# A two-layer decoder on one core: the order of loads, small transfers and projections at the start of an attention

**Profile.** How to read it: one execution, slowest core, us unless ns; L and a number is a source line. 1 busy time by engine, 2 the same in 40 slices (tenths; PEclk the granted TensorE clock), 3 DMA queues, 4 the chain that set the end, 5 groups by cost and what they waited for, 6 DMA issues and landing times. The chain is left out here.

```text
span 803.4 us, 12775 instructions
## 1 busy us (share of the span) xinstructions
PE 670.0 (83%) x4418; PEld 528.4 (66%) x4454; DVE 451.0 (56%) x979; ACT 279.9 (35%) x639; POOL 185.5 (23%) x222
## 2 busy tenths in 40 slices
PE   8346997867668899999999998877988799999993
PEld 7223564454545788898898887644555588888882
DVE  1221568577676655465464466533463367777777
ACT  4204343765142615262263152312344332222220
POOL 4200001121010404151152042430010123343421
PEclk9755999788779999999999999965998989999998
DMA  5988420010000001011020000694411001111101
GB/s 174 207 286 265 79 43 2 0 34 1 0 1 1 3 28 41 1 38 33 1 75 0 0 1 2 144 236 133 80 42 41 1 2 59 39 49 49 39 20 52
DMA packets 36893, 46.24 MB, mean 58 GB/s; under 512 B 4336, under 2 KB 28784, under 8 KB 36848
## 3 DMA queue, kind: packets, MB, share of 16 engines
q1 hardware_dynamic: 36848, 45.65, 21.2%
HBM read 31.81 MB, written 13.63 MB: 57 GB/s over the span
## 5 line engine op out<-in xcount | busy, mean ns | idle before, releaser
L1537 DVE TENSOR_REDUCE nmx<-pS 128x4 f32<-128x1024 f32 (+1 forms) x48 | 58.7, 1224 | 106.3 <-PE pS L518 106.3
L1278 ACT ACTIVATE pbuf<-pTO 128x1024 f32<-128x1024 f32 x48 | 49.1, 1023 | 112.8 <-PE pTO L538 112.8
L1128 POOL TENSOR_TENSOR pbuf<-pbuf,rinv 128x512 f32<-128x512 f32 x48 | 49.9, 1040 | 150.2 <-DVE rinv L1580 150.2
L1268 ACT ACTIVATE pbuf<-pS,nmax 128x128 f32<-128x128 f32 (+1 forms) x128 | 52.3, 417 | 92.5 <-DVE nmax L1574 92.4
L1134 POOL TENSOR_TENSOR rstd<-veps,mhalf 128x2 f32<-128x2 f32 x24 | 16.7, 697 | 278.2 <-DVE veps L1602 278.0
L1377 ACT ACTIVATE sg<-pS 128x512 f32<-128x512 f32 x34 | 20.3, 597 | 106.3 <-PE pTO L731 54.2
L918 PEld LDWEIGHTS pG<-wr,hid 128*128 128x128 f32 x408 | 53.2, 191 | 5.0 <-issue 2.5
L1953 DVE SCALAR_TENSOR_TENSOR X<-pG,cwe,X 128x256 f32<-128x256 f32 x136 | 56.2, 476 | 0.0
L918 PE MATMUL pG<-wr,hid 128*128 128x256 f32 x408 | 54.4, 283 | 2.2 <-DVE X L1953 2.2
L871 PE MATMUL pG<-stk,qr 128*128 128x512 f32 x192 | 51.5, 407 | 5.3 <-DVE prT L1756 3.2
L731 PE MATMUL pS<-XTr,wr 128*128 128x512 f32 x204 | 55.5, 409 | 0.0
(11 more groups left out here) (202 smaller groups left out, 1415.0 us busy)
## 6 DMA issues: line engine op xcount, KB each, us to landing
stk<-qk_stacks SPq DMA_DIRECT2D x64, 192.0 KB, 4.5
wqkv<-in_wexp SPq DMA_DIRECT2D x17, 384.0 KB, 3.0
qk_stacks<-kr SPq DMA_DIRECT2D x8, 512.0 KB, 8.4
qk_stacks<-qr SPq DMA_DIRECT2D x8, 512.0 KB, 9.2
ww<-in_wwide SPq DMA_DIRECT2D x8, 512.0 KB, 3.6
qk_stacks<-kr SPq DMA_DIRECT2D x8, 256.0 KB, 7.7
qk_stacks<-qr SPq DMA_DIRECT2D x8, 256.0 KB, 8.6
X<-in_x SPq DMA_DIRECT2D x4, 256.0 KB, 4.8
```

The lines of the kernel that those rows point to most:

```text
L1128: pool.tensor_tensor(v, v, rinv[:, u % N_P, 0:n].unsqueeze(2).broadcast_to(list(v.shape)), ALU.mult).then_inc(normed.sem, 1)
L1268: e = act.activation(dst[:, h, :], src[:, h, :], ACT.Exp, bias=nmax[:, u % N_P, h:h + 1], accum_out=rsum[:, u % N_P, h:h + 1])
L1278: act.activation(pexp[:, n % N_E, :, :], pTT[:, :, :], ACT.Exp).then_inc(n_exp.sem, 1)
L1537: dve.reduce_max(dst, pSS[:, :, :].rearrange("p e (h k) -> p e h k", h=4 if kind == "first" else 2), AX.X, negate=True).then_inc(n_max.sem, 1)
```

**Starting point.**

| | before |
|---|---|
| median of three runs | 809.36 us |
| the profiled execution | 805.84 us, span 803.4 us |
| TensorE busy (matmul / weight load) | 670.0 / 528.4 us |
| VectorE, ScalarE, GpSimd busy | 451.0, 279.9, 185.5 us |
| moved by DMA | 46.24 MB, 36,893 packets |
| granted TensorE clock, mean | 0.906 |

**Computes.**

```python
def reference(x, ctx_512, ...):            # x 4 x 256 x 256, ctx 4 x 256 x 64, float32
    x = _layernorm(x + _L0_attn_ref(x, ...))        # 16 heads of 16, causal
    x = _layernorm(x + _L0_xattn_ref(x, ctx_512, ...))
    x = _layernorm(x + _L0_ffn_ref(x, ...))         # weights enter by their signs
    x = _layernorm(x + _L1_attn_ref(x, ...))        # 16 query heads of 128 in 4 groups, causal
    x = _layernorm(x + _L1_xattn_ref(x, ctx_512, ...))  # 16 heads of 16, causal
    x = _layernorm(x + _L1_ffn_ref(x, ...))         # 16 experts, top 4, and a shared one
    return x

def _L0_attn_ref(x, Wqkv, bqkv, Wout, bout):
    q, k, v = jnp.split(jnp.einsum('bsh,oh->bso', x, Wqkv) + bqkv, 3, axis=-1)   # then by heads
    scores = jnp.einsum('bhqd,bhkd->bhqk', q, k) * hd ** (-0.5)
    scores = jnp.where(causal, -jnp.inf, scores)
    attn = jax.nn.softmax(scores, axis=-1)
    out = jnp.einsum('bhqk,bhkd->bhqd', attn, v)
    return jnp.einsum('bsh,oh->bso', out, Wout) + bout

def _L0_ffn_ref(x, W_g, W_u, W_d):
    def ternary_matmul(x, w):
        return jnp.matmul(x, jnp.sign(w).T)
    xq = activation_quant(rms_norm(x))
    p = jax.nn.silu(ternary_matmul(xq, W_g)) * ternary_matmul(xq, W_u)
    return ternary_matmul(p, W_d)
```

**Modification.** Four things. The two small transfers of a maximum go from SyncE's queue to ScalarE's, one step later. The projections of batches 0 to 3 are offset by 0, 3, 15 and 27 steps, where it was 0, 3, 6 and 9; the stores and ScalarE's copies go with them, and this holds for both attentions that use the stream. The loads are put in another order: the V weights ahead of the first stacks, the other weights further behind in the steps. The signs are taken in steps 30 to 35.

```diff
 SH = T_LAG + 2
+EARLY = (0, 3, 15, 27)
...
         def early(s):
-            return [(b, s - 3 * b) for b in range(B)]
+            return [(b, s - EARLY[b]) for b in range(B)]
...
# SyncE
-            def load_max(sub, b, half):
-
-                result(sp, "mT", sub, b, half)
-                for e in range(2):
-                    dst = stk[64 * e + KQ:64 * e + KT, slot(b), 0, 4 * half:4 * half + 4, :].bitcast(F32)
-                    sp.dma_start(dst.rearrange("p a (t q) -> p (a t) q", t=2),
-                                 mT[8 * e:8 * e + 8, half, :].bitcast(F32)).then_inc(m_land[slot(b)][half], 16)
...
                             if o == 6 * half - 5 and b >= 2:
                                 load_stacks(sub, b, half)
-                            if o == 6 * half + 8:
-                                load_max(sub, b, half)
...
             load(wqkv[:, :, 0:D], w[:, :, 0:D], "q")
-            for b in range(1, B):
-                load(X[:, 2 * b:2 * b + 2, :], x[:, 2 * b:2 * b + 2, :], f"xb{b}")
+            load(X[:, 2:4, :], x[:, 2:4, :], "xb1")
+            load(wqkv[:, :, 2 * D:3 * D], w[:, :, 2 * D:3 * D], "v")
+            load(bv[:, :], t["bv"].partition_broadcast(P), "bv")
             for b in range(2):
                 ones_row(b)
-            stream(0, -6, -1)
-            load(wqkv[:, :, 2 * D:3 * D], w[:, :, 2 * D:3 * D], "v")
-            load(bv[:, :], t["bv"].partition_broadcast(P), "bv")
+            for b in range(2, B):
+                load(X[:, 2 * b:2 * b + 2, :], x[:, 2 * b:2 * b + 2, :], f"xb{b}")
+            stream(0, -6, 0)
             load(cx[:, :], t["ctxT"], "ctx")
-            stream(0, -1, 4)
             load(bout[:, :], t["bout"].partition_broadcast(P), "a0")
...
             load(bet[:, :], t["beta"].partition_broadcast(P), "x1")
+            stream(0, 0, 10)
             load(raw[:, 0, :, :], t["wgT"].rearrange("(c p) n -> p c n", p=P), "f")
             load(raw[:, 1, :, :], t["wuT"].rearrange("(c p) n -> p c n", p=P), "f")
             for part in range(2):
                 load(wd_raw[part], t["wdT"].rearrange("(c p) n -> p c n", p=P)[:, 4 * part:4 * part + 4, :], "f")
-            stream(0, 4, 9)
+            stream(0, 10, 26)
             load(pes[:, :, :], t["pe"], "w")
...
             load_group_out(slice(0, 1))
-            stream(0, 9, STEPS_END[0])
+            stream(0, 26, STEPS_END[0])
...
# ScalarE
+            def load_max(sub, b, half):
+
+                result(act, "mT", sub, b, half)
+                for e in range(2):
+                    dst = stk[64 * e + KQ:64 * e + KT, slot(b), 0, 4 * half:4 * half + 4, :].bitcast(F32)
+                    act.dma_start(dst.rearrange("p a (t q) -> p (a t) q", t=2),
+                                 mT[8 * e:8 * e + 8, half, :].bitcast(F32)).then_inc(m_land[slot(b)][half], 16)
...
                     for half in range(2):
+                        if o == 6 * half + 9:
+                            load_max(sub, b, half)
                         if o == T_LAG + 6 * half + 8:
                             copy_out(sub, b, half)
...
-                if sub == 0 and stop > 2 and 12 <= s < 18:
-                    sign_weights(s - 12)
+                if sub == 0 and stop > 2 and 30 <= s < 36:
+                    sign_weights(s - 30)
```

**Estimate beforehand.** Where the change acts, waits in the start, not an engine, were taken as the bound. First attention: -24 - 6 + 5 + 2 + 3 = -20 us; whole kernel: 809 - 20 - 3 = 786 us, range 775 to 798.

**Effect.** The edit saved 0.75% of the run time.

The kernel after takes 803.88 us (median of 12 runs, 798.17 to 815.56) where the kernel before, timed with it, takes 808.72 us (12 runs, 805.64 to 812.27). The ratio is 0.9925, interval 0.9903 to 0.9948: faster by 0.75%, some 6 us, where 23 us were forecast, and above the range. The profiled execution took 798.17 us, with a span of 796.1 us against 803.4 us; it is the shortest of the twelve, so the traces differ by 7.3 us where the ratio says 6.

The account below looks back on a forecast made before the run.

Parts of the forecast that it names:

- The two waits of 13.9 and 10.4 us: TensorE's idle times at the start, for the V weights and the first maximum; removing both was to save 24.3 us.
- The maxima's own queue: First attention: another queue takes the first maximum from behind 3 MB of feed-forward weights, removing its 10.4 us wait.
- forecast -20 us: Sum for the first narrow attention: -24 - 6 + 5 + 2 + 3 = -20 us.
- "+5": First attention: two projections, some 9 us of TensorE, come back inside the stream, half hidden in waits for the reduction.
- the "3" for that competition: First attention: +3 us because the maxima compete with the weights for the DMA engines.
- forecast -2 to -4 us: Second narrow attention, 505 to 560 us: two projections less in front were to save 2 to 4 us.
- 6 us for steps that ran at half clock: First attention, steps 6 to 18: some 6 us of work at half clock, counted as saved.
- The way to the other side: Late projections before exponentials, third stacks behind 3 MB of weights: 25 to 30 us stalls, steps 12 to 36; 814 us; slower 0.03.

**Why the prediction was too high by three quarters of the gain.**

The main cause: the change is two changes of opposite sign. With the maxima on ScalarE's queue, the loads in their new order and the signs at step 30, but the projections left where they were (6 and 9 steps), the kernel takes 786.9 us, ratio 0.9741 to before. That this is nearly the forecast 786 us is in part luck: in the first attention 15 us were won there, and the forecast's terms without the late projections make 25. Moving the projections of batches three and four to steps 15 and 27 on top of that gives 803.9 us, 0.9925. The late projections cost nearly 2%, about 15 us, and the intervals stay apart (0.9652 to 0.9831 and 0.9903 to 0.9948). The two traces, 14.7 us apart, put 8.2 us of it in the second narrow attention and 1.1 us in the first; the other 5.4 us lie in stretches where neither kernel has a late projection (3.2 us up to the end of the wide attention, 2.1 us behind the second narrow one). With the late projections in the first attention alone the kernel takes 794.1 us, 0.9840.

Point by point:

- **The two waits of 13.9 and 10.4 us go away: right.** After the change TensorE waits 0 us for the V weights and 1.9 us for the first maximum. They had to go together: with the V weights early alone the wait for the maximum grew from 10.4 to 23.6 us and the time did not change beyond the noise (ratio 0.9977, 0.9940 to 1.0013). ScalarE still stood 32.1 us at the signs ahead of the exponentials, and the maximum still stood in a queue behind the weights; which of the two alone would have held the kernel was not tried.

- **The maxima's own queue is worth its place: right, and more than was said.** With it put back on SyncE's queue the kernel took 811.1 us, 1.0048 to before, 10 us more than with it on ScalarE's. The trace shows one maximum ready at 77.9 us and issued at 84.24 us, because SyncE was issuing the loads in front of it; TensorE stood idle for 6.4 us and ran at half clock after that. The Trainium skill, DMA: Bandwidth & Descriptors, section "Issuing engines are not separate DMA queues", has it that issuing from several engines saves only the time of issue, which is usually small beside the transfer. Here it was not small: 6.4 of the 13.3 us from the maximum's being ready to its use. The same page's section "Queues, rings and completion order" says that each DMA engine takes packets from the queues it has work for in turn, and consumes one queue in its order. The traces bear that out in part. Behind the feed-forward weights on SyncE's queue the first maximum was used 11.9 us after its issue began (kernel before), on ScalarE's queue 5.2 us after (kernel after); but with the projections in front, also on ScalarE's queue, it was 9.1 us, with the DMA share at 1.12 over 38 to 46 us. How the 10 us divide between the order of issue and the order in the queue, no run here separates.

- **First attention, forecast -20 us: -14.0 measured at step 42.** The term that was mis-sized first is the work that comes back, "+5". The two projections at 30.9 to 41.2 us and 54.2 to 65.3 us take 13.6 us of TensorE with their gaps (5.6 + 1.8 and 0.9 + 3.5 + 1.8), much of it at half clock: 3.78 us for eight matmuls that take 1.99 at the full rate. The kernel before had 2.0 us of that in the stream, so +11.6. The forecast had half of the work hidden in the waits for the reduction; 1.1 us was, at 39.4 us, and the other waits stay at 1.3 us each. In the front that work cost nothing, as step 0 comes with the stacks at 23.7 to 25.0 us in every trace. But undoing it would not have brought the -20 either. With the projections in front, step 6 is reached at 32.5 us and not 38.3, and then transfers are waited for (2.1, 4.7 and 2.6 us) with the DMA engines at 1.07 over 40 to 60 us; the lead at step 42 is 15.1 us and not 14.0. There the forecast's sum without its "+5" would be -25. The second term that was mis-sized is the "3" for that competition: the three waits make 9.3 us. The late projections added 11.6 us of work to the stream and cost only 1 to 4 us by step 42, since without them these transfers are waited for.

- **Second attention, forecast -2 to -4 us for the projections taken from the front: wrong in sign.** Measured from the end of the wide attention to step 42, the change costs 5.3 us (the lead falls from 11.9 to 6.6). Both runs that keep its projections in front gain 2.9 us there (from 16.2 to 19.1 and from 13.2 to 16.1). In the second attention the change moves nothing but the projections and the maxima, so a gain of 3 us was real, but came from the maxima's queue (a wait of 3.2 us for a maximum has become one of 0.7), and the late projections cost 8.2 us. The step that failed is "two projections less in front bring -2 to -4 us": the front there did become 2.9 us shorter (19.3 us from the last V product to step 0, was 22.2), but 6.2 us of it is now idle, and steps 0 to 24 grew from 44.3 to 52.5 us.

Where those 8 us are is seen in the groups of TensorE over steps 0 to 24 of the second attention, first of the kernel after (busy us and mean ns, then idle before):

```profile
L626 PE MATMUL pG<-XT,xq 128*128 128x256 f32 x16 | 7.1, 616 | 0.0
L621 PE MATMUL pG<-cx,xkv 64*128 64x256 f32 x8 | 4.1, 664 | 0.8 <-DVE XT L1631 0.8
...
L605 PE MATMUL pG<-ident,X 128*128 128x128 f32 x8 | 2.2, 434 | 4.0 <-DVE X L1610 4.0
```

and then with the projections back in front:

```profile
L626 PE MATMUL pG<-XT,xq 128*128 128x256 f32 x8 | 3.8, 654 | 0.0
```

Three groups of 13.4 us busy, with 4.8 us of idle time in front of them, stand where one of 3.8 us does. Over all of TensorE in these steps it is 7.1 us more of busy time (40.5 against 33.4) and 4.0 us more of idle time, 11.1 us; less the 2.9 us by which the front is shorter, 8.2 us. The transposes wait for the layer normalisation of a batch on VectorE, and everything behind them in TensorE's order waits too.

- **The clock.** The forecast counted 6 us for steps that ran at half clock. It came back only in part: over 0 to 80 us the granted clock rose from 0.72 to 0.81, but over 24 to 38 us it is 0.55 where it was 0.77, and over 540 to 560 us 0.61 where it was 0.50. The idle 8.9 us before the first scores are not the main reason: filled with dummy matmuls up to the scores, steps 0 to 6 took 13.2 us instead of 14.3 and the kernel 801.6 us, 0.9906, with 0.9925 inside its interval. Nor are the waits of 1.3 us between scores and reduction enough by themselves: with the projections back in front they are there too (1.33, 1.11 and 1.32 us), and the clock stays at 1.00 over 24 to 38 us. There TensorE has matmuls of a projection and of V, 1.99 us each, between the scores of steps 0 to 6. That it is this work which kept the clock up fits all these traces, and was not tried alone. The Trainium skill, TensorE: Matmul & The Clock Gate, section "HAM oscillation — how this bites in real kernels", tells of a kernel whose clock falls again and again in gaps in which it waits for data; this trace agrees, with 0.50 before the first scores and after them 3.78 us for what takes 1.99. Filling the first gap alone brought no gain clear of the noise.

- **The way to the other side.** The forecast's rival had late projections ahead of exponentials, and the third batch's stacks behind 3 MB of weights, with 25 to 30 us of new stalls. Its first half is the mechanism that the runs show, at about half the size (15 us); its second half did not come: in the kernel after, the third batch's stacks are not waited for.

What stays open: how the 15 us divide exactly between the two attentions and what lies behind them. Between step 42 of the first attention and the end of the wide one the lead over before changes by -2.1 to +1.8 us in the traces with the maxima on ScalarE's queue, and the clock granted over 130 to 260 us differs too (0.84 to 0.88). Each place is read from one execution per kernel, so a share of 2 or 3 us is rough.

**What to carry to other kernels.**

Work that stands where its engine must wait for a round trip anyway is free. Moved later it costs what the place there makes of it: here 8 us where hardly anything else was waited for, and 1 to 4 us for 11.6 us of work where transfers were waited for anyway. So before moving it find what sets the start of the next step. Judge each part of a change for every stage that shares the code: here a table of four offsets was laid out for one stage and cost 8 us in the other. Two waits in series on one path add up only if both go, and a stretch in which the DMA engines are full gives back part of what is won in it.

**What was not expected of the hardware.**

Sixteen transfers of 4 KB per attention, moved to another queue, are worth 10 us (1.0048 against 0.9925); one of them, left with SyncE, was ready 6.4 us before SyncE had issued the loads in front of it. A queue of its own does not make such a transfer quick: with the projections in front the first maximum was used only 9.1 us after its issue began, with the DMA share at 1.12. And TensorE kept fully busy for 8.87 us up to its first scores still fell to a mean clock of 0.76 over the next 14 us, with idle times of 1.3 us between groups.
